# A decoder's merged heads and experts: the values product with scores moving, in column tiles, and an earlier place for the small loads

## What was changed

For units 8 to 15 the sides are exchanged: 32 values (or 32 ones, for the sum) are the stationary side and 128 columns of scores move; four heads go to four column tiles of one bank. ScalarE copies the bank (heads on partitions) to SBUF, and TensorE transposes it back by four 128x128 transposes, ahead of expert i = 7. The gating weights, the gelu biases, two constants and the shared expert's weights get buffers of their own and are loaded at the start of the phase, between the loads of lnw and lnb; the first chunk of the other experts' weights is loaded right after the last product.

```diff
-CHUNKS = ((SHARED, SHARED + 1), (0, 3), (3, NE))
+CHUNKS = ((0, 3), (3, NE))
...
+        w1s = sb("w1s", [P, KT, HID1])
+        w2s = sb("w2s", [P, D])
+        gw = sb("gw", [P, KT, P])
+        b1 = sb("b1", [P, FN])
+        rscale = sb("rscale", [P, 1])
+        iota8m = sb("iota8m", [P, QT, NE])[:]
+        ones = sb("ones", [P, 32])
+        turned = [part(sc[i], 0, (4, P)) for i in range(2)]
...
         def pv_of(q):
+            if q >= 4:
+                return banks[:, 6:8, 0:D].rearrange("p b (h c) -> p b h c", c=HW)
             return banks[:, 6:8, 0:H1 * (HW + 1)].rearrange("p b (h c) -> p b h c", c=HW + 1)
...
                 if i == 0:
                     sp.wait_ge(s_prod, G)
-                for tile, source in ((gw, dram["gate1"]), (b1, dram["f_b1"]), (rscale, dram["rscale"]),
-                                     (iota8m, dram["iota8m"]), (b2, dram["f_b2"]),
-                                     (bs2, dram["rows"][:, R_BS2])) if i == 0 else ():
-                    sp.dma_start(tile, source).then_inc(s_small, 16)
+                    sp.dma_start(b2, dram["f_b2"]).then_inc(s_biases, 16)
+                    sp.dma_start(bs2, dram["rows"][:, R_BS2]).then_inc(s_biases, 16)
...
             sp.dma_start(lnw[:], dram["rows"][:, R_LNW]).then_inc(s_in, 16)
+            for tile, source in ((gw[:], dram["gate1"]), (b1[:], dram["f_b1"]), (rscale[:], dram["rscale"]),
+                                 (iota8m, dram["iota8m"]), (w1s[:], dram["f_w1"][:, :, SHARED]),
+                                 (w2s[:], dram["f_w2"][:, SHARED])):
+                sp.dma_start(tile, source).then_inc(s_small, 16)
             sp.dma_start(lnb[:], dram["rows"][:, R_LNB]).then_inc(s_in, 16)
...
+            def heads(u):
+
+                b, q = u % B, u // 2
+                pe.wait_ge(s_mul, u + 1)
+                if u == B:
+                    pe.wait_ge(s_ones, 1)
+                if u % 2 == 0:
+                    pe.wait_ge(s_va[q % 2], 16 * (q // 2) + 16)
+                    banks_read(pe, q)
+                for what in range(2):
+                    for m in range(QT):
+                        for g in range(2):
+                            for j in range(4):
+                                n = 4 * g + j
+                                at = 256 * what + P * g
+                                ins = pe.matmul(
+                                    banks[32 * j:32 * j + 32, 6 + u % 2, at:at + P],
+                                    ones[:] if what else va[q % 2][:, u % 2, m, n * (HW + 1):n * (HW + 1) + HW],
+                                    kh[1][:, m, H1 * n + b, :], start=(what + m + g == 0), stop=True, skip_group_check=True)
+                ins.then_inc(s_heads, 1)
+
+            def heads_back(u):
+
+                pe.wait_ge(s_heads_out, u - B + 1)
+                for i in range(4):
+                    ins = pe.transpose(banks[:, 6 + u % 2, i * P:(i + 1) * P], turned[u % 2][:, i], ident[:])
+                ins.then_inc(s_pv, 1)
...
                     if i == 5 and f < 4:
-                        values(B + 2 * f)
-                        values(B + 2 * f + 1)
+                        heads(B + 2 * f)
+                        heads(B + 2 * f + 1)
+                    if i == 7 and f < 4:
+                        heads_back(B + 2 * f)
+                        heads_back(B + 2 * f + 1)
...
+            def heads_out(u):
+                act.wait_ge(s_heads, u - B + 1)
+                if u == B:
+                    act.wait_ge(s_back, G)
+                if u >= B + 2:
+                    act.wait_ge(s_pv, u - 1)
+                act.copy(turned[u % 2].rearrange("p i v -> p (i v)"), banks[:, 6 + u % 2]).then_inc(s_heads_out, 1)
...
+                    if i == 5 and f < 4:
+                        for u in (B + 2 * f, B + 2 * f + 1):
+                            heads_out(u)
```

More of the change, by code:

```diff
@@ L1985, in cross_attention_and_experts @@
         placed, at = {}, 0
-        for name, shape in (("w1", (KT, FN, HID1)), ("w2", (FN, D)), ("gw", (KT, P)), ("b1", (FN,)), ("b2", (D,)),
-                            ("bs2", (D,)), ("rscale", (1,)), ("iota8m", (QT, NE))):
+        for name, shape in (("w1", (KT, NE, HID1)), ("w2", (NE, D)), ("b2", (D,)), ("bs2", (D,))):
             size = int(np.prod(shape))
@@ L1995, in cross_attention_and_experts @@
             at += size
-        w1, w2, gw, b1, b2, bs2, rscale, iota8m = (
-            placed[n] for n in ("w1", "w2", "gw", "b1", "b2", "bs2", "rscale", "iota8m"))
+        w1, w2, b2, bs2 = (placed[n] for n in ("w1", "w2", "b2", "bs2"))
+        w1s = sb("w1s", [P, KT, HID1])
[6 more added lines that the diff above has]
+        turned = [part(sc[i], 0, (4, P)) for i in range(2)]
         pm = banks[:, 0].rearrange("p (k s) -> p k s", k=KT)
@@ L2042, in cross_attention_and_experts @@
         s_small = sem("small_loads")
+        s_biases = sem("biases")
+        s_ones = sem("ones")
+        s_heads = sem("heads")
+        s_heads_out = sem("heads_out")
         s_weights = [sem(f"weights{i}") for i in range(len(CHUNKS))]
@@ L2177, in _ @@
             load_x4(5)
-            load_weights(2)
             load_values(5)
@@ L2243, in token_bias @@
                 if f == 0:
-                    pool.wait_ge(s_small, 16 * 6)
+                    pool.wait_ge(s_biases, 32)
                 pool.wait_ge(s_fturned, f + 1)
@@ L2409, in weights_of @@
             def weights_of(f, i):
-                if f == 0:
-                    pe.wait_ge(s_weights[0 if i == 0 else 1 if i <= 3 else 2], 32)
+                if f == 0 and i > 0:
+                    pe.wait_ge(s_weights[0 if i <= 3 else 1], 32)
             def hidden(f, i):
@@ L2419, in hidden @@
                 for k in range(KT):
-                    ins = pe.matmul(ph[(f * FN + i) % 2], w1[:, k, ORDER[i]], xT[f % 2][:, k], start=(k == 0), stop=(k == KT - 1))
+                    ins = pe.matmul(ph[(f * FN + i) % 2], w1s[:, k] if i == 0 else w1[:, k, i - 1], xT[f % 2][:, k], start=(k == 0), stop=(k == KT - 1))
                 ins.then_inc(s_h, 1)
@@ L2431, in outer @@
                 for qt in range(QT):
+                    if f == 0 and i == 0:
+                        pe.wait_ge(s_biases, 32)
                     if i == 0:
                         pe.matmul(fo[f % 2][:, qt], gT[f % 2][:, qt], b2, start=True, stop=False)
-                    ins = pe.matmul(fo[(f + i) % 2][:, qt], h[i % 3][:, qt * P:(qt + 1) * P], w2[:, ORDER[i]],
+                    ins = pe.matmul(fo[(f + i) % 2][:, qt], h[i % 3][:, qt * P:(qt + 1) * P], w2s[:] if i == 0 else w2[:, i - 1],
                                     start=(i != 0), stop=True)
                 ins.then_inc(s_o, 1)
+            def heads(u):
[22 more added lines that the diff above has]
+                ins.then_inc(s_pv, 1)
             turn_tokens(0)
@@ L2608, in _ @@
             dve.memset(eps[:], LN_EPS).then_inc(s_w, 1)
+            dve.memset(ones[:], 1.0).then_inc(s_ones, 1)
             made = [0]
@@ L2661, in variance @@
                 vt = q // 4
-                total = pv_of(q)[:, :, :, HW]
+                total = pv_of(q)[:, :, :, HW] if q < 4 else banks[:, 6:8, D:2 * D].rearrange(
+                    "p b (h c) -> p b h c", c=HW)[:, :, :, 0]
                 floor = eT[:, vt, 16 * (q % 4):16 * (q % 4) + 16].rearrange("p (b h) -> p b h", b=2)
```

## The computation

```python
C = (qk + k_hop) * D                      # per batch b and head h: 256 x 256
normalizer = jnp.maximum(jnp.abs(jnp.sum(C, axis=-1, keepdims=True)), jnp.exp(-max_log_D))
Cn = C / (normalizer + EPS)
h = Cn @ vh                               # then a norm per head, a residual and a layernorm
...
h = jax.nn.gelu(jnp.einsum('bsd,edh->bseh', x, W1) + b1, approximate=False)
y = jnp.einsum('bseh,ehd->bsed', h, W2) + b2
expert_out = jnp.einsum('bse,bsed->bsd', gate_full, y)
shared = jax.nn.gelu(x @ Ws1 + bs1, approximate=False) @ Ws2 + bs2
return expert_out + shared
```

## Baseline

| what | before |
|---|---|
| median of 3 runs (lowest to highest) | 1339.59 us (1335.24 to 1339.94) |
| the profiled execution: its time, its span | 1328.56 us, 1326.5 us |
| granted TensorE clock, mean over the span | 0.894 of full |
| busy: TensorE, VectorE, ScalarE, GpSimd | 82%, 49%, 39%, 41% |
| the values product, L2358: 384 matmuls of 33 columns | 61.7 us busy |
| L2358 in the chain of waits, share of the span | 5% |
| 8 transposes of L2314 in one piece of that chain | 0.87 us, and 1.97 us just after a long wait |
| 4 matmuls of L2420 in one piece of that chain | 1.13 us, and 1.86 us right behind a values block |
| one small load in SyncE's queue (L2140) | 0.43 us |

### Its profile

The page is one execution under the profiler, slowest core; times in us unless marked ns, Lnnn a source line. Parts: engine busy times, 40 slices in busy tenths (PEclk is TensorE's granted clock), DMA queues, the critical chain, the costliest instruction groups (busy, mean ns, idle before and its releaser), DMA issues. The chain is left out here.

```text
span 1326.5 us, 25430 instructions
## 1 busy us (share of the span) xinstructions
PE 1088.4 (82%) x9490; PEld 856.2 (65%) x9490; DVE 649.8 (49%) x1429; ACT 512.0 (39%) x998; POOL 538.6 (41%) x650
## 2 busy tenths in 40 slices
PE   6989999999988725999960978629999969988897
PEld 4665666666655415999950756428777848877686
DVE  3336656656654430311107423356676665556555
ACT  1445555555545211333311222325555543333343
POOL 6766766766777731222215630112422273300000
PEclk8899999999989857999985989959999978778999
DMA  5567667567544429999924552256688771100000
GB/s 172 192 220 272 213 232 260 204 231 287 169 147 161 162 102 376 323 386 367 346 91 138 187 167 72 87 178 209 231 290 286 243 255 58 49 16 17 9 17 24
DMA packets 104695, 246.99 MB, mean 186 GB/s; under 512 B 16576, under 2 KB 54416, under 8 KB 98576
## 3 DMA queue, kind: packets, MB, share of 16 engines
q1 hardware_dynamic: 71488, 129.24, 28.0%
q0 software_dynamic: 33104, 116.33, 25.7%
HBM read 171.98 MB, written 73.53 MB: 185 GB/s over the span
## 5 line engine op out<-in xcount | busy, mean ns | idle before, releaser
L1075 POOL DMA_INDIRECT r_buf<-in_rpe,r_cur x288 | 280.7, 975 | 125.5 <-issue 70.0
L779 DVE TENSOR_REDUCE a_nm<-a_sc 128x4 f32<-128x1024 f32 (+2 forms) x106 | 121.7, 1148 | 126.5 <-PE a_sc L500 126.2
L645 ACT ACTIVATE a_pT<-a_tr 128x1024 f32<-128x1024 f32 (+1 forms) x106 | 102.3, 965 | 131.3 <-PE a_tr L502 130.2
L500 PE MATMUL a_sc<-a_km,a_qm 32*128 32x256 f32 (+2 forms) x968 | 120.1, 372 | 4.1 <-DVE a_nm L779 4.1
L502 PE MATMUL a_tr<-a_qm,a_km 32*128 32x256 f32 (+2 forms) x968 | 117.3, 366 | 2.9 <-ACT a_pT L645 2.9
L500 PEld LDWEIGHTS a_sc<-a_km,a_qm 32*128 32x128 f32 x968 | 78.2, 191 | 42.3 <-issue 35.3
L1290 ACT ACTIVATE e_h<-e_ph,e_b 128x128 f32<-128x128 f32 x184 | 52.6, 368 | 113.6 <-PE e_ph L1249 113.6
L2420 PE MATMUL x_banks<-x_rT,qblk 128*128 128x256 f32 x288 | 83.0, 414 | 16.1 <-ACT x_rows L2580 12.0
L2803 DVE SCALAR_TENSOR_TENSOR x_rT<-x_banks,x_rows,x_rT 128x256 f32<-128x256 f32 x128 | 55.8, 478 | 77.5 <-PE x_banks L2434 77.1
L1249 PEld LDWEIGHTS e_ph<-e_xsT,e_w 128*128 128x128 f32 x736 | 88.1, 197 | 2.8 <-DVE e_xsT L1304 1.7
L1249 PE MATMUL e_ph<-e_xsT,e_w 128*128 128x128 f32 x736 | 88.6, 280 | 1.0 <-DVE e_xsT L1304 1.0
(11 more groups left out here) (325 smaller groups left out, 2100.2 us busy)
## 6 DMA issues: line engine op xcount, KB each, us to landing
pos_rows<-r_buf POOLq DMA_DIRECT2D x72, 512.0 KB
x_rows<-pos_rows SPq DMA_DIRECT2D x72, 512.0 KB, 4.7
e_w<-in_w POOLq DMA_DIRECT2D x23, 1024.0 KB, 6.6
e_w<-in_w SPq DMA_DIRECT2D x23, 1024.0 KB, 8.3
xs_by_expert<-a_zeros SPq DMA_DIRECT2D x32, 608.0 KB
r_buf<-in_rpe,r_cur POOLq DMA_INDIRECT x288
work<-centred SPq DMA_DIRECT2D x8, 528.0 KB, 5.2
xq<-runmax SPq DMA_DIRECT2D x8, 512.0 KB, 6.4
```

The lines of the kernel that those rows point to most:

```text
L500: last_s = pe.matmul(out, lhsT, rhs, start=(s[0] == L1), stop=True, skip_group_check=True)
L645: act.activation(pT[n % 4][:, :, 0:width], bank_of("t", at)[:, :, 0:width], ACT.Exp).then_inc(s_exp, 1)
L779: dve.tensor_reduce(dst, src, AX.X, ALU.max, negate=True).then_inc(s_max, 1)
L1075: pool.indirect_dma_start(out=self.buf[i][:, j, :], out_offset=None, in_=self.dram["rpe"], in_offset=bass.IndirectOffsetOnAxis(ap=self.cur ...
```

## Measured

Faster: a run takes 2.4% less time than it did.

| kernel | median us (lowest to highest, runs) | ratio to before, 95% interval |
|---|---|---|
| before | 1339.76 (1335.24 to 1341.32, 4) | |
| the change | 1308.12 (1304.2 to 1308.55, 4) | 0.9763 [0.9733, 0.9793] |

The change takes 31.6 us off. The profiled execution of the change took 1308.55 us with a span of 1307.0 us. The two spans differ by only 19.5 us: in the profiled execution of before the phase's first matmul starts at 886.42 us, and in that of the change at 897.90 us, though nothing that runs ahead of it was edited. So the two traces are compared by stretches.

The account below looks back on a forecast made before the run. TensorE was taken to set the pace where the change acts. Blocks save 22.6 us, transposes back cost 3.6, expert matmuls regain 2.5, loads cancel: net 21.5 us, giving 1318 us, 8 in 10 between 1307 and 1328.

Parts of the forecast that it names:

- the new block costs 6 us: Values product, first four expert units: 6 us a block against a mean of 11.65, saving 22.6 us over four.
- the transposes that turn the new result back cost 3.6 us: Transposes back after the new values product: 3.6 us added over four blocks, at 0.87 us for 8; copies on idle ScalarE.
- half of what the experts' matmuls behind the blocks lose at the lower clock comes back, 2.5 us: Expert matmuls behind three blocks run at the lower clock for about 3.5 us; half the loss returns, 2.5 us.
- what the earlier loads gain at the gating and lose at the phase's start cancels: Early loads: about 2 us gained before the gating, about 2.2 us lost as six issues delay the lnb load; these cancel.
- The strongest way to a slower kernel: New values blocks: column tiles take turns, 0.109 us a matmul, 14 us a block, 1353 us in all; chance of slower 0.03.

## Afterwards

### Why the prediction was right, and where its sizes were off

The prediction was 1318 us, with 1307 to 1328 as the range; the measured time was 1308.12 us against 1339.76 us. The direction, the place and the mechanism were right: the values product in column tiles is cheaper, it lies in the chain of waits, and the denser work brings the clock up. Several sizes were not, and one loss was not foreseen.

**The main cause.** The four blocks of the values product in the merged stage, which lie in the chain of waits, fell from 46.60 to 18.07 us; that is 28.5 of the 30.9 us by which the merged stage became shorter. With the new product alone, all loads as before, the kernel took 1302.8 us, and with the loads alone 1340.9 us, no measurable difference from before. Two things make the difference. The first is the overlap of four column tiles: with the same 128 matmuls ordered so that in each batch one tile finishes before the next begins, a block took 11.24 us instead of 3.63 us, both at the full granted clock, and the kernel 1330.9 us. The second is the clock. Three of the four old blocks were granted 0.51 to 0.58 of it and left TensorE at the lower level. At the 1.71 us for 16 that the old matmuls took at the higher level, 256 of them cost 27.4 us, so by this estimate some 19 of their 46.6 us were the clock's. Four new blocks at the higher level throughout would be 14.5 us; so at equal clock the new form is worth 12.9 of the 28.5 us, and the clock the other 15.6. With the old product unchanged in form but cut into four pieces between experts, the quickest execution took 1305 us, with most pieces at 1.71 us, and others up to 1331 us; there TensorE also idled 6.3 us less, so that kernel does not show the clock's share alone. The clock alone shows in the old product cut into eight pieces: one sequence of matmuls took 12.3 us at a clock of 1.00 and 23.5 us at 0.51 in the same execution, TensorE being busy throughout both. The new product does not only cost less, it is also the one that kept or regained the higher clock in every block of the two profiled kernels with its overlap: all four blocks ended there.

**Step: the new block costs 6 us,** between 8.1 us at the lower clock and some 4 us at the higher. It measured 3.63, 3.70, 5.37 and 5.37 us, 4.5 us in the mean. The price at the higher level was about right (3.63 us); no block ran at the lower level throughout, so 8.1 us was not measured. The mix was too cautious, as two blocks never saw the lower clock. That is 5.9 us over four blocks.

**Step: the transposes that turn the new result back cost 3.6 us** (32 of them at 0.87 us for eight make 3.5). They cost nothing that can be seen: they stand in no piece of the chain of waits, since VectorE set the pace where they run. By this trace the term should have been zero.

**Step: half of what the experts' matmuls behind the blocks lose at the lower clock comes back, 2.5 us.** The eight such matmuls behind each of the four blocks went from 14.1 to 7.8 us in all, 6.3 us.

**Step: what the earlier loads gain at the gating and lose at the phase's start cancels.** It did: with the loads alone no difference from before could be measured. The stretch from the last matmul of the rows product to VectorE's last gating operation fell from 15.5 to 13.8 us, 1.7 us where about 2 was said. The loss at the phase's start was smaller than the 2.2 us forecast (six issues of 0.43 us would even be 2.6): the first transposes began 9.03 us instead of 8.07 us after the first matmul, and by the last rows product the two traces were level (192.4 against 192.5 us).

**What was not foreseen** is what took part of this back. The sizes above would make some 38 us, with 1.2 us more in the first experts, and 30.9 came out, so about 7 us were given back between the blocks. The trace shows where. Behind the first block three gating operations on VectorE took 3.80 us instead of 0.51, and a fourth 0.41 us instead of 0.16: GpSimd's preparation of the next decay, which used to run while the long block kept VectorE idle, now runs beside the gating. That is 3.5 us. TensorE, which waited for this gating, then ran its next matmuls at a mean clock of 0.68 and took 1.5 us longer over them. Behind the second block three gating operations cost 1.5 us in the same way. That is 6.5 of the 7 us. The Trainium skill, page "SBUF — State Buffer", section "SBUF: two separate sides", says that VectorE operations with two SBUF inputs and GpSimd operations that read SBUF take a shared pair of ports in turn, for a whole instruction each. The trace agrees: the two-input operations took 0.98, 1.82 and 1.00 us and ended with GpSimd's, while a reduction with one input between them took its usual 0.17 us. Behind the third block, where GpSimd did nothing beside them, the same operations took 0.17 us each. No run moved GpSimd's work away, so this cause is read from the trace alone.

**That the range held is in part luck.** The blocks, the transposes and the experts' clock were all sized on the cautious side, 13.3 us together. Without the unforeseen loss the time would have been near 1301 us, below the range.

**The strongest way to a slower kernel,** column tiles that take turns instead of overlapping, was named with 14 us a block and 1353 us in all. With the loops ordered that way a block took 11.2 to 12.9 us and the kernel 1330.9 us, 0.4% less than before: it would not have been slower, as its blocks ran at 1.00 and 0.87 of the clock and left TensorE at the higher level.

### What to carry to other kernels

Where one side of a product is only 32 wide and sits on the moving side behind a full weight load, exchange the sides, put four products into four column tiles, and let consecutive matmuls go to different tiles: here 28 ns against 88 ns a matmul hung on the loop order alone, and without the overlap the new blocks took 48.3 us, no less than the 46.6 of the old ones. The Trainium skill, page "TensorEngine Tiling (Array Packing)", section "When to Use Tiling", names this exchange with four column tiles for a moving side of 32; the trace agrees, with 46.60 us for four blocks before and 18.07 after. Read the granted clock of a block before pricing its replacement: here a block near 0.5 had a second price, in itself and in what followed it, and the new form gave back most of both. Look also at where the block stands: cut into four pieces between the experts, the old product came in its quickest execution within 3.1 us of the change's merged stage. And ask what other engines did in the shadow of the block that is shortened, as they will run beside something else.

### What the runs showed of the hardware

A TensorE that is busy without a gap can fall to its lower clock and stay there. The first old block, inside unbroken work since 1094.75 us, ran at 1.00 up to about 1113.5 us and at 0.53 from there to its end at 1117.08. In another, 64 matmuls of 33 columns, 12.12 us of unbroken work, were granted 0.58, and a sequence of such matmuls between the experts' own ran 23.45 us at 0.51, with the wide matmuls in it at 1.86 us for four instead of 0.94. Two units of one execution with the same matmuls differed by a factor of 1.9 in this way. The twelve runs of that kernel, which has the old product in eight pieces, went from 1318 to 1353 us as the mean clock went from 0.895 to 0.871, where the kernel before, run beside it, stayed between 1330 and 1344 us. Work with 128 moving columns in four tiles also fell to the lower clock, behind a wait of TensorE, but came up again inside its block of 5.37 us.
